# Context rows on both partition halves, weights of the last feed-forward summed earlier, and a third result bank

**Profile.** How to read it: one execution, slowest core, us unless ns; L and a number is a source line. 1 busy time by engine, 2 the same in 40 slices (tenths; PEclk the granted TensorE clock), 3 DMA queues, 4 the chain that set the end, 5 groups by cost and what they waited for, 6 DMA issues and landing times. The chain is left out here.

```text
span 497.7 us, 7275 instructions; the slowest of 8 cores (477.7 to 497.7 us)
## 1 busy us (share of the span) xinstructions
PE 381.0 (77%) x2383; PEld 270.7 (54%) x2383; DVE 314.0 (63%) x1199; ACT 220.0 (44%) x486; POOL 62.7 (13%) x52
## 2 busy tenths in 40 slices
PE   0265482599667989889988899999889777677963
PEld 0011151388427878763556899732556664664843
DVE  4478876389784599979075697539555354925053
ACT  1377994388533946724351410242444243221522
POOL 2034408595000000000000000000000000500000
PEclk9999757599975999999999899999959887677698
DMA  8890050220368657564000039995000000000000
GB/s 200 245 284 23 0 207 0 68 102 1 80 260 263 266 187 279 192 262 182 0 1 1 1 127 319 342 353 210 1 1 1 2 0 3 0 2 0 1 1 9
DMA packets 6296, 55.70 MB, mean 112 GB/s; under 512 B 1090, under 2 KB 2290, under 8 KB 3058
## 3 DMA queue, kind: packets, MB, share of 16 engines
q1 hardware_dynamic: 6114, 55.18, 33.0%
q10 hardware_dynamic: 144, 0.05, 0.0%
HBM read 55.13 MB, written 0.10 MB: 111 GB/s over the span
## 5 line engine op out<-in xcount | busy, mean ns | idle before, releaser
L1249 PEld LDWEIGHTS psum<-xn_t,slots 128*128 128x128 f32 x544 | 68.4, 203 | 1.6
L1249 PE MATMUL psum<-xn_t,slots 128*128 128x100 f32 x544 | 68.4, 286 | 0.0
L1265 PE MATMUL psum<-slots,work 128*100 128x256 f32 x208 | 50.9, 387 | 7.7 <-ACT work L1302 2.3
L149 PE MATMUL psum<-ones_b,ident_b 128*128 128x128 bf16 x498 | 40.0, 248 | 11.6 <-PEq L90 11.6
L149 PEld LDWEIGHTS psum<-ones_b,ident_b 128*128 128x128 bf16 x498 | 36.6, 113 | 18.3 <-issue 17.0
L1917 DVE SCALAR_TENSOR_TENSOR work<-work 128x128 f32<-128x128 f32 x200 | 43.3, 285 | 0.1
L1265 PEld LDWEIGHTS psum<-slots,work 128*100 128x100 f32 x208 | 33.1, 170 | 18.2 <-issue 4.4
L529 PE MATMUL psum<-work 128*128 128x361 bf16 x96 | 31.9, 463 | 14.1 <-DVE work L475 12.8
L261 ACT ACT_TABLE_LOAD x20 | 25.7, 1283 | 20.8 <-PEq L90 19.5
L1609 ACT ACTIVATE work<-psum 128x100 f32<-128x100 f32 (+5 forms) x41 | 17.1, 420 | 33.2 <-PE psum L201 32.3
L529 PEld LDWEIGHTS psum<-work 128*128 128x128 bf16 x96 | 10.7, 120 | 34.0 <-issue 17.7
(11 more groups left out here) (381 smaller groups left out, 799.8 us busy)
## 6 DMA issues: line engine op xcount, KB each, us to landing
slots<-in_f_experts SPq DMA_DIRECT2D x8, 2048.0 KB, 10.4
slots<-in_f_experts SPq DMA_DIRECT2D x8, 1536.0 KB, 7.8
slots<-in_l SPq DMA_DIRECT2D x2, 2048.0 KB, 13.0
slots<-in_f SPq DMA_DIRECT2D x2, 2048.0 KB, 12.9
slots<-in_l SPq DMA_DIRECT2D x1, 4074.0 KB, 22.4
slots<-in_w SPq DMA_DIRECT2D x1, 3072.0 KB, 15.4
ctx_all_t<-in_l SPq DMA_DIRECT2D x1, 2496.0 KB, 10.0
rows<-in_rows SPq DMA_DIRECT2D x1, 1572.5 KB
```

The lines of the kernel that those rows point to most:

```text
L149: pe.matmul(c.psum[:, bank, 0:P], c.ident_b[:, :], c.ones_b[:, :], start=True, stop=True)
L1249: last = pe.matmul(c.psum[:, bank, j * S:(j + 1) * S], w[:, k, (f0 + j) * P:(f0 + j + 1) * P], c.xn_t[:, k, :], start=(k == 0), stop=(k == ...
L1265: last = pe.matmul(c.psum[0:S, 6 + e % 2, 0:D], h[:, u % RING_H, j, :], w_down[:, f0 + j, :], start=(f0 + j == 0), stop=(f0 + j == FT - 1))
```

**Timings so far.**

| what | value |
|---|---|
| time, median of the runs | 496.13 us |
| profiled execution: time, span of its slowest core | 499.44 us, 497.7 us |
| span and mean granted clock, core 5 (slowest) | 497.7 us, 0.882 |
| span and mean granted clock, core 0 (fastest) | 477.7 us, 0.905 |
| TensorE, VectorE, ScalarE busy, core 5 | 381.0 us (77%), 314.0 us (63%), 220.0 us (44%) |
| granted clock of core 5 in 322 to 355 us, 355 to 392, 392 to 411, 411 to 440, 440 to 497 | 1.00, 0.86, 0.82, 0.76, 0.78 |
| granted clock in 440 to 478 us, cores 0 and 2 (spans 477.7 and 484.8 us) | 0.92, 1.00 |
| layer 1's four key tiles of 100 columns, TensorE, from 245.19 us | 3.14 us |
| ScalarE's idle time ahead of each unit in the second experts | 4.77 us |
| VectorE's idle time in layer 1's projections, until the scores | 12.53 us |

**Task.**

```python
    x = x + jnp.tanh(g_xattn[1]) * _L1_xattn_ref(_layernorm(x, axis=-1), ctx_768, ...)
...
    x = x + jnp.tanh(g_xattn[2]) * _L2_xattn_ref(_layernorm(x, axis=-1), ctx_768, mask_BxS2_bf1, ...)
...
    x = x + jnp.tanh(g_ffn[3]) * _L3_ffn_ref(_layernorm(x, axis=-1), L3_ffn_w_gate, L3_ffn_w_up, L3_ffn_w_down)
```

**Patch.** A context's last 64 rows and the matching weight rows are now held twice, on partitions 0 to 63 and 64 to 127. Every other tile of a context projection takes the upper copy, and puts its 64-row product first, so that it follows the 64-row product of the tile ahead, which took the lower copy. The last feed-forward's weights are all loaded at the start of the second experts, into the context buffer and the free end of slot 1; ScalarE sums their absolute values there in six pieces, a matmul with ones and one reduction in `l2_qkv` make the totals, and VectorE only rounds, into slot 1. In experts that aren't gated, banks 5, 6 and 7 hold the down projections in turn, in place of 6 and 7, and the up projections rotate over five banks in place of six.

```diff
...
@@ -553,8 +554,9 @@
     sp.dma_start(c.rows[:, :], dram["rows"].broadcast_to([P, NROWS])).then_inc(ld["rows"], 16)
-    for k, r in CK:
-        sp.dma_start(c.ctx[0:r, k, 0:M], dram["ctx_t"][k * P:k * P + r, 0:M]).then_inc(ld["masks"], 16)
+    sp.dma_start(c.ctx[:, 0, 0:M], dram["ctx_t"][0:P, 0:M]).then_inc(ld["masks"], 16)
+    for half in range(2):
+        sp.dma_start(c.ctx[half * HALF:(half + 1) * HALF, 1, 0:M], dram["ctx_t"][P:C, 0:M]).then_inc(ld["masks"], 16)
     sp.dma_start(c.mask8, dram["mask"].broadcast_to([S, M])).then_inc(ld["masks"], 16)
@@ -1137,6 +1139,13 @@
 
+def context_rows(i):
+
+
+    whole, rest = (0, slice(0, P)), (1, slice(HALF * (i % 2), HALF * (i % 2) + HALF))
+    return (rest, whole) if i % 2 else (whole, rest)
+
+
 class Router:
...
@@ -1218,8 +1227,12 @@
     gates_t = wk.take(S, rows=E)
-    banks = [(0, 1), (2, 3), (4, 5)] if gated else [(n,) for n in range(6)]
+    unused = wk.take(6, F3_HALF, dt=BF16) if beside is not None else None
+    banks = [(0, 1), (2, 3), (4, 5)] if gated else [(n,) for n in range(5)]
     NB = len(banks)
+    downs = (6, 7) if gated else (5, 6, 7)
+    ND = len(downs)
+    OF_BIAS = downs.index(7)
     with c.stage(name, "up", "acted", "gated", "combined", "turned", "taken", "biased", "bg_chain", "bg_act",
@@ -1256,13 +1269,13 @@
 
-                    if e >= 2:
-                        pe.wait_ge(combined, e - 1)
-                    if e == 1 and b_down is not None:
+                    if e >= ND:
+                        pe.wait_ge(combined, e - ND + 1)
+                    if e == OF_BIAS and b_down is not None:
                         pe.wait_ge(biased, 1)
                 w_down = expert_at(e)[2]
                 for j in range(GF):
-                    last = pe.matmul(c.psum[0:S, 6 + e % 2, 0:D], h[:, u % RING_H, j, :], w_down[:, f0 + j, :],
+                    last = pe.matmul(c.psum[0:S, downs[e % ND], 0:D], h[:, u % RING_H, j, :], w_down[:, f0 + j, :],
                                      start=(f0 + j == 0), stop=(f0 + j == FT - 1))
@@ -1283,7 +1296,11 @@
         def _(act):
-            extra = iter(()) if func is not ACT.Gelu or background is None else background.act(act, bg_act, bg_dve)
+            extra = iter(())
+            if beside is not None:
+                extra = beside(act, unused)
+            elif background is not None:
+                extra = background.act(act, bg_act, bg_dve)
             router.scalar(act, diff_ready, exp_ready)
@@ -1325,7 +1342,7 @@
                     dve.wait_ge(combined, e)
-                dve.scalar_tensor_tensor(c.x[:, 0, :], c.psum[0:S, 6 + e % 2, 0:D], c.gates_e[:, e:e + 1],
+                dve.scalar_tensor_tensor(c.x[:, 0, :], c.psum[0:S, downs[e % ND], 0:D], c.gates_e[:, e:e + 1],
                                          c.x[:, 0, :], ALU.mult, ALU.add).then_inc(combined, 1)
@@ -1393,13 +1410,13 @@
 
+        sp.dma_start(c.ctx_all_t[:, 0:F3_FIRST], c.dram["f3"][:, 0:F3_FIRST]).then_inc(c.landed["f3"], 16)
+        sp.dma_start(c.slots[:, 2 * SLOT - F3_REST:2 * SLOT], c.dram["f3"][:, F3_FIRST:]).then_inc(c.landed["f3"], 16)
         for n in range(2 * E - 2, 2 * E):
             sp.wait_ge(c.slot_used, n - SLOTS + 1)
             load_slot(c, sp, n)
-        src = c.dram["f3"][:, SLOT:]
-        sp.dma_start(c.ctx_all_t[:, 0:src.shape[1]], src).then_inc(c.landed["f3"], 16)
         for name, lo, hi, slot, used in (("l2", 0, SLOT, 2, E + 3), ("l2", SLOT, 2 * SLOT, 3, E + 4),
-                                         ("f2", 0, SLOT, 0, E + 5), ("f3", 0, SLOT, 1, E + 8),
+                                         ("f2", 0, SLOT, 0, E + 5),
                                          ("l3", 0, 2 * SLOT, 4, E + 8)):
@@ -1407,8 +1424,19 @@
     router = Router(c, c.gates["g_ffn"][:, 1:2], c.routers[:, 1], True, (c.landed["small"], 16 * SMALL_LOADS))
+    ffn = c.W3F = layer3_ffn_weights(c)
+
+    def sum_ffn_weights(act, unused):
+
+        for _ in range(3):
+            yield
+        act.wait_ge(c.landed["f3"], 32)
+        for i, w in enumerate(ffn.halves):
+            act.activation(unused[:, i], w, ACT.Abs, accum_out=c.t_sums[:, i:i + 1])
+            if i % 2:
+                yield
     experts(c, "f1_experts", router, F, ACT.Silu, True, expert_at, lambda e: ring_landed(c, E + e), E, background=c.s4d,
-            refill=refill)
+            refill=refill, beside=sum_ffn_weights)
 
...
@@ -1661,18 +1689,20 @@
     def keys(o, lo, hi):
-        return ("act", [((0, hi - lo), P, w_k[0:r, k, o * P:(o + 1) * P], c.ctx[0:r, k, lo:hi], k == 0, k == 1)
-                        for k, r in CK], lambda eng, bank: to(a.k_t[:, o, lo:hi])(eng, bank, "act"))
+        return ("act", [((0, hi - lo), P, w_k[rows, k, o * P:(o + 1) * P], c.ctx[rows, k, lo:hi], n == 0, n == 1)
+                        for n, (k, rows) in enumerate(context_rows(o))],
+                lambda eng, bank: to(a.k_t[:, o, lo:hi])(eng, bank, "act"))
 
     def values(n):
         lo, w = chunks[n]
-        return ("act", [((0, INNER), w, c.ctx[0:r, k, lo:lo + w], w_v[0:r, k, :], k == 0, k == 1) for k, r in CK],
+        return ("act", [((0, INNER), w, c.ctx[rows, k, lo:lo + w], w_v[rows, k, :], i == 0, i == 1)
+                        for i, (k, rows) in enumerate(context_rows(n))],
                 lambda eng, bank: to(a.v[0:w, n, :, :])(eng, bank, "act"))
 
 
     OUTS = INNER // P
     FIXED = M + NPR
-    tiles = linear_t(pr_t, w_p, FULL, 2, lambda o: ("act", to(c.ctx[0:CK[o][1], o, M:FIXED])))
+    tiles = linear_t(pr_t, w_p, FULL, 2, lambda o: ("act", to(c.ctx[:, o, M:FIXED])))
     fixed_chunks = [n for n, (lo, w) in enumerate(chunks) if lo + w <= FIXED]
@@ -1684,7 +1714,7 @@
     images = len(tiles)
-    tiles += linear_t(c.xn_t, w_i, FULL, 2, lambda o: ("act", to(c.ctx[0:CK[o][1], o, FIXED:KEYS])))
+    tiles += linear_t(c.xn_t, w_i, FULL, 2, lambda o: ("act", to(c.ctx[:, o, FIXED:KEYS])))
     tiles += linear_t(c.xn_t, w_q, FULL, OUTS, lambda o: ("act", to(a.q_t[:, o, :], 64.0 ** -0.5)))
@@ -1729,15 +1759,20 @@
                .then_inc(null_set, 1)
-    tiles = []
+    ffn = c.W3F
+    tiles = [("dve", [((0, 6), P, c.ones[:, :], c.t_sums[:, 0:6], True, True)],
+              lambda dve, bank: dve.tensor_reduce(c.t_sums[:, 8:11], bank[:, 0:6].rearrange("p (w h) -> p w h", h=2), AX.X,
+                                                  ALU.add))]
     for o in range(INNER // P):
-        products = [((0, M), P, w_kv[0:r, k, o * P:(o + 1) * P], c.ctx[0:r, k, 0:M], k == 0, k == 1) for k, r in CK]
+        products = [((0, M), P, w_kv[rows, k, o * P:(o + 1) * P], c.ctx[rows, k, 0:M], i == 0, i == 1)
+                    for i, (k, rows) in enumerate(context_rows(o))]
         who = "act"
         tiles.append((who, products, (lambda o, who: lambda eng, bank: to(a.k_t[:, o, 1:KEYS])(eng, bank, who))(o, who)))
     for n, (lo, w) in enumerate(chunks):
         for g in range(2):
-            products = [((0, 512), w, c.ctx_all[0:r, k, lo:lo + w],
-                         w_kv[0:r, k, INNER + g * 512:INNER + (g + 1) * 512], k == 0, k == 1 and n > 0) for k, r in CK]
+            products = [((0, 512), w, c.ctx_all[rows, k, lo:lo + w],
+                         w_kv[rows, k, INNER + g * 512:INNER + (g + 1) * 512], i == 0, i == 1 and n > 0)
+                        for i, (k, rows) in enumerate(context_rows(g))]
             if n == 0:
@@ -1745,20 +1780,12 @@
     last_values = tiles.pop()
-    ffn = c.W3F = layer3_ffn_weights(c)
 
     def round_ffn_weights(dve, link):
 
-        dve.wait_ge(c.landed["f3"], 32)
-        ternary_sums(dve, c, ffn.ternary).then_inc(ffn.summed, 1)
-        dve.wait_ge(ffn.totalled, 1)
         link(ternary_scales(dve, link, c, ffn.ternary, c.t_sums[:, 8:11]))
-        for i, (w, out, _, _) in enumerate(ffn.ternary):
+        for i, w, out in ffn.parts:
             ternary_write(dve, link, c, i, w, out)
-
-    def total_ffn_weights(pool):
-        pool.wait_ge(ffn.summed, 1)
-        pool.partition_all_reduce(c.t_sums[:, 8:11], c.t_sums[:, 0:3], P, ROP.add).then_inc(ffn.totalled, 1)
     rows = c.xn[:, 0, :]
@@ -1766,7 +1793,7 @@
                  norms=[(c.x[:, 0, :], rows), (rows, rows)], needs=needs, spare=round_ffn_weights,
-                 pool_work=total_ffn_weights, func=ACT.Exp)
+                 func=ACT.Exp)
 
@@ -2207,15 +2234,17 @@
     W = Names()
-    ws = Arena(c.slots, SLOT)
-    W.g, W.u = ws.take(KD, 1024), ws.take(KD, 1024)
-    wa = Arena(c.ctx_all_t)
-    W.d = wa.take(8, D)
-    W.summed, W.totalled = (c.nc.alloc_semaphore(f"f3_weights_{s}") for s in ("summed", "totalled"))
-    W.q_g, W.q_u, W.q_d = (wa.take(*dims, dt=BF16) for dims in ((KD, 1024), (KD, 1024), (8, D)))
+    raw = Arena(c.ctx_all_t)
+    g, u, d0 = raw.take(2 * F3_HALF), raw.take(2 * F3_HALF), raw.take(F3_HALF)
+    assert raw.at == F3_FIRST
+    d1 = c.slots[:, 2 * SLOT - F3_REST:2 * SLOT]
+    ws = Arena(c.slots, SLOT, 2 * SLOT - F3_REST)
```

(29 more changed lines are left out.)

**Forecast.** TensorE was taken to bound the kernel where the change acts. Terms: 5.3 (layer 2 pairs) - 0.3 (new tile) + 3.6 (layer 1) + 2.9 (third bank) = 11.5 us, so 496.1 becomes 484.6 us, range 478.5 to 490.5.

**Outcome.** Run time went down by 2.8%.

The changed kernel took 483.38 us (median of 4 runs, 482.19 to 484.29), the kernel before 496.68 beside it: ratio 0.9716, 95% interval 0.9684 to 0.9748, so 2.8% faster. 484.6 us was forecast. Ratios, and the means of core spans further down, count undisturbed runs alone, and so may differ from the quotient of two medians.

The account below looks back on a forecast made before the run.

Parts of the forecast that it names:

- Layer 1's projections: Layer 1's context projections: two key pairs at 0.92, one value pair at 1.05, two short key pairs at 0.39 save 3.6 us.
- Layer 2's projections at full clock: Layer 2's context projections: four key and two value pairs save 5.3 us, less 0.3 for the new tiny tile.
- the new tile of sums: Tiny added tile in layer 2's projections, claimed to cost 0.3 us.
- The key tiles: Layer 2's eight key tiles, 12.88 us before: four neighbouring pairs, each claimed to save 0.8 us.
- The value tiles: Layer 2's value tiles, 1.06 us per product: two neighbouring pairs, each claimed to save 1.05 us.
- Layer 2's projections in the slowest core: The same layer 2 saving, 5.3 us less 0.3, counted in full towards the kernel's time.
- The clock as the way to the other side: Denser TensorE work brings the lower clock earlier or longer, giving back 11.5 us: 497 us; no separate chance, within 2% 0.37.
- Third result bank: First experts: a third result bank removes waits of 2.04 and 1.41 us, counted as 2.9 us saved.
- VectorE out of the way: Layer 2's projections: VectorE loses its 6.39 us weight wait and 6.8 us of sums, ends near 340, doesn't limit the gain.
- sums on ScalarE for nothing: Second experts: the sums fall into ScalarE's idle time of 4.77 us per unit and cost nothing.

**Why the prediction was right in the sum, and where its steps missed.**

The main cause of the gain is that the 64-row products of neighbouring context tiles run on opposite partition halves and follow each other. With every such product back on the lower half and second in its tile, and all else of the change kept, the kernel took 0.9935 of the time before, where the changed kernel took 0.9716 and, measured again, 0.9807. The mean span of the eight cores was 488.6 us without the pairs, and 478.4 and 479.0 with them. Layer 1's projections went from 24.30 to 19.87 us in every core of the changed kernel's first profile, and layer 2's from 31.10 to 25.92 where the clock was full: 9.6 us together. Part of this is the order alone: with the tiles' order as changed, but every product on the lower half, layer 2's projections took 29.17 us and layer 1's 22.6, so the order gave 1.9 us of 5.2 in layer 2 and, against 24.0 us with neither, 1.4 of 4.1 in layer 1. The opposite halves gave the rest. 483.4 us were measured and 484.6 forecast, but the steps were off in ways that cancelled, and that the two numbers lie so near is luck.

- **Layer 1's projections, 3.6 us forecast, 4.4 measured.** The forecast let two 64-row products at once cost what one does, and the 128-row products what they did. The mechanism was right, and the term too small: the 128-row products of this stage fell by 0.8 us (values 4.4 to 4.1, long keys 3.9 to 3.7, short keys 1.8 to 1.5). In layer 2's keys they fell from 7.0 to 6.2 us, and the same with the order changed alone, the products staying on one half.
- **Layer 2's projections at full clock, 5.0 us forecast, 5.2 measured, by another sum.** With the new tile of sums ahead of them, which took 0.2 us and not the 0.3 that the forecast put down without a measured figure, it is 5.0. The key tiles gave 3.8 us (12.88 to 9.12) and not 3.2. The value tiles gave 1.3 and not 2.1: of the two value pairs that the forecast counted, only one ran as a pair. In the first chunk the one-row product with the null value lies between the two 64-row products, and the four matmuls behind it still took 2.17 us. The three tiles after that went from 6.36 to 5.13.
- **Layer 2's projections in the slowest core, 5.0 us forecast, 0.3 measured.** This is the step that failed: the forecast took the stage's full clock for granted. In 7 of 8 cores TensorE was granted 1.2 GHz for about 10 us in this stage (0.52 in 325 to 335 us of core 0), and it took 30.77 us. In the kernel before, without any pairs, and with pairs in layer 1 only, none of the 24 cores had that, and the stage took 31.1 us in each. Two cores of the last of these began the stage at 310 to 311 us behind second experts of 45.05 us, just as the changed kernel's cores did, and stayed at full clock until 350. So the changed stage brings the lower clock on, in most cores, though not in all: core 1 of the changed kernel, with the same stages ahead, had 25.92. That it takes the opposite halves is not shown: with the order alone changed, two of eight cores had the lower clock in this stage too, and took 37.33 and 38.32 us.
- **The clock as the way to the other side: half right.** The forecast's rival was that denser work brings the lower clock earlier and gives the gain back. The lower clock did come earlier, but the time wasn't given back. Between the two slowest cores, the attention behind the stage took 39.13 us and not 42.67, the second experts took 45.07 and not 46.86 us, without the stretch at the lower clock that they had before (277 to 281 us, granted 0.60 in core 5), and the last stages gained 1.8. These 7.1 us weren't forecast, and they made good the missing 4.7 of layer 2 and 1.3 of the third bank. They are no gain to count on. With two result banks, the second experts had 46.7 us in all eight cores again, and the changed kernel measured again had from 45.0 to 48.0. And the attention took 39.1 to 39.6 us in six of the seven cores that had undisturbed second experts and no pairs in layer 2. In these six it was 70.2 to 70.7 us from the start of layer 2's projections to the third router, and 69.9 in seven cores of the changed kernel: there the lower clock took back nearly all of layer 2's pairs. Over all cores they are worth more. With pairs in layer 1 only, the mean span of the eight cores was 483.2 us, and with both 479.0, measured beside it.
- **Third result bank, 2.9 us forecast, 1.6 measured** (1.8 between the two slowest cores). The waits for VectorE went (3.6 us), as forecast, but ScalarE with its background work was next: TensorE's waits for it rose from 1.4 to 3.8 us. The forecast left out that wait of 1.4 us, which was in the trace of before. With two banks put back alone the first experts took 67.3 us again, but the mean span of the eight cores was 479.0 us, as in the changed kernel measured again, so the whole time doesn't show this gain.
- **VectorE out of the way, and sums on ScalarE for nothing: right.** VectorE ended its rounding at 328.1 us, 15 us ahead of the scores (at 327.1 and 10 us ahead in core 1, at full clock), and the second experts grew by nothing. With the load and the sums put back as before, and the pairs kept, VectorE ended at 341.29 us and held the stage to 28.53 us, and to 29.9 and 30.8 us in cores where the weights landed later: 2.6 to 4.8 of the pairs' 5.2 us in that stage depend on the early sums.

The Trainium skill says, in "TensorE: Matmul & The Clock Gate", section "Part 3: Packing small matmuls", that matmuls in distinct row groups run at the same time, and gives 3.07 times for four tiles of 32 rows. By that rule the key pairs should cost half, and the trace agrees: 7.0 to 3.5 us for the sixteen 64-row matmul records. The same section says that weight loads overlap running matmuls only when the row group differs. That rule doesn't account for the order's share: 64-row products behind each other on the same half also got faster, 7.0 to 5.9 us. What that share goes with is the number of changes between 128-row and 64-row products. In layer 2's keys there were 8 in place of 15 for 1.36 us, in its last three value tiles 3 in place of 5 for 0.38 us, 0.19 us for each in both.

Open: why such a change costs that, and what decides in which stage a core is granted the lower clock. No run here tells that apart.

**What to carry to other kernels.**

Where a contraction leaves a remainder of 64 rows, hold it on both partition halves, alternate, and put the two remainders next to each other with nothing between; look at the trace for a small product that separates them. Where a second copy has no room, the order alone is worth having: it gave about a third of the gain here. Then look at what else ends with that stage, since here at least half of the gain in one stage hung on moving VectorE's sums out of it. Compare stages at the same granted clock and over all cores: a stretch at half clock cost one stage 4.9 us, and two measurements of one kernel were 3.6 us apart by the slowest core (483.4 and 487.0) but 0.6 by the mean span of the eight cores (478.4 and 479.0).

**What was not expected of the hardware.**

- Products of the same number of rows in a row are faster than alternating ones, on the same half too: 128-row key products 7.0 to 6.2 us, 64-row ones 7.0 to 5.9 (16 matmul records each, 361 columns, fp32), and 29.17 against 31.11 us for the stage. By an estimate from these stages, each change of the row count costs 0.19 us.
- TensorE fell to the lower clock in a stretch in which it was busy all the time (10.00 of 10.00 us, granted 0.52), 13 us after a dense stage had begun, and in 7 of 8 cores at nearly the same place (324 to 336 us).
- A product over one row costs about as much as one over 128: 1.12 us for its two records of 512 columns, 2.17 for four of the others.
